# A delta-rule head on one core: N from PSUM in one step, later sums and roots, earlier convolution

## The chip, the cores and the metric

One core of a Trainium2 chip runs the whole kernel. Engines: TensorE (PE, its weight loads PEld), VectorE (DVE), ScalarE (ACT), GpSimd (POOL), SyncE (SP, DMA issue). The metric is device time in microseconds.

## The reference, cut to what matters

Two layers over x of 4 x 256 x 256; each adds an attention part and a feed-forward part to x. The second layer's attention is a gated delta rule: for each of 16 key heads (with two value heads each) q, k and v are projected, go through a causal convolution of four taps and a silu, q and k are normed, and then

```python
def step(state, inp):
    q_t, k_t, v_t, b_t, d_t = inp
    state = state * d_t[..., None, None]
    Sk = jnp.einsum('bhi,bhij->bhj', k_t, state)
    delta = (v_t - Sk) * b_t[..., None]
    state = state + jnp.einsum('bhi,bhj->bhij', k_t, delta)
    o = jnp.einsum('bhi,bhij->bhj', q_t, state)
    return (state, o)
...
y = o * jax.nn.silu(zz)
y = y * jax.lax.rsqrt(jnp.mean(y * y, axis=-1, keepdims=True) + 1e-06) * norm_w
out = jnp.einsum('btv,ov->bto', y.reshape(B, T, VDIM), W_out)
```

## The kernel before, in words

The first layer (`layer0_phase`) is not touched. `layer1_phase` computes the delta rule in chunks of 128 tokens: 4 batches of 2 chunks, for 2 value heads v. Within a chunk the step is a triangular system; its matrix N = -(k k^T) with decay is inverted by doubling blocks, in six levels (2, 4, 8, 16, 32, 64). The 16 heads run one after the other, unrolled, and the order of the work on each engine is written out by hand, in each engine's own `body`, with semaphores between the engines. An engine executes its queue in order, so a wait holds up all that stands behind it. In a head (the wiring of `body`):

- **Begin.** TensorE transposes v (L770), projects two quarters of the gate z (L746), multiplies keys with keys and queries for four batches (`products`, L783 and L784; two banks in turn, so batch b waits until DVE and ScalarE have read batch b - 2), and runs twelve matmuls of the next head's projection (L729). ScalarE copies v (L1106), takes tanh of z (L1099), copies query products, scaled by the reciprocal of the key sums (`copy_qk`, L1124 and L1125), and squares the head before's y (`square_y`, L1169) for its norm. DVE (`matrices`) scales the key products and takes out the upper part with the table strict3 (L1346, L1348, into kk), multiplies by the decay per value head (L1353, into N), and sums the squared y (`sum_y`, L1421). POOL multiplies decays by query products (`decayed`, L1637) for two batches, then scales the head before's y (`scale_y`, L1629), then does the other two. At the end of the begin ScalarE takes the roots of the key sums (`key_norm`, L1094, with a table load for Sqrt) and of y's (`root_y`, L1173), and rounds N (L1131).
- **Inversion** (`invert`). DVE puts the pairs into TT (L1365), TensorE transposes TT (L821), ScalarE copies that to T (L1136). Then each level for each v: a corner on TensorE (L796), a masked copy of it to X on DVE (L1372), two products, a grow (L806, L810), on TensorE, and two copies back, T (L1144) and TT (L1148), on ScalarE. Between them, by lists named fill, stand pieces of the next head (projections L729, convolution inputs L1077 and L1078, convolution steps L1318, tanh L1083 with a table load, silu gates L1324) and of the head before (transposes of y L892, copies L1178, output projection L903, additions L1406). `key_norm` releases POOL to scale v (L1652, L1654); then POOL adds a negative identity to N (L1660) and masks the next head's decays (L1623).
- **Residual phase**: for two chunks three rounds of apply (L846), copy (L1154, L1159, L1393), residual (L858) and sum (L1388), with the rest of the next head's convolution (lists mid and end), its squares (L1088), key sums (L755) and `guard` (L1335 to L1339) between.
- **Outputs** (L879 to L881) and gating (`gate_o`, L1415).

Of the kernel before, what the change touches and what calls it, by code (L numbers as in the profile page):

```python
# [15 lines left out]
ALU = mybir.AluOpType  # L16
# [3 lines left out]
P = 128  # L20
B, S, D = 4, 256, 256
T = B * S
NT = T // P
# [536 lines left out]
def layer1_phase(nc, xnT, acc, y, ident, tabs, a, norm_w, g_dram, psum, cleared):  # L560
# [9 lines left out]
    with ExitStack() as ctx:  # L570
# [10 lines left out]
        knorm = m.sb("d_knorm", [P, NT])  # L581
        krec = m.sb("d_krec", [P, NT])
        qeps = [m.sb(f"d_qeps{k}", [P, NT]) for k in range(2)]
# [4 lines left out]
        th = yT  # L588
# [9 lines left out]
        with ExitStack() as early:  # L598
# [24 lines left out]
        kk = [m.sb(f"d_kk{k}", [P, 3, P]) for k in range(2)]  # L623
        qk = [m.sb(f"d_qk{k}", [P, 3, P]) for k in range(2)]
# [7 lines left out]
        ysq = m.sb("d_ysq", [P, NT, P])  # L632
# [11 lines left out]
                 "conv_step sil_done kss_done krec_done kk_done n_done p_done plain_done tt1_done xp_done sz_done "  # L644
# [71 lines left out]
        def _(pe):  # L716
# [16 lines left out]
            def project_z(slot, i, n):  # L733
# [3 lines left out]
                elif n == 2:  # L737
                    pe.wait_ge(s["kss_done"], i * 2 + 2)
                else:
                    pe.wait_ge(s["kss_done"], i * 2 + 1)  # L740
# [32 lines left out]
            def products(i, b):  # L773
# [4 lines left out]
                else:  # L778
                    pe.wait_ge(s["kk_done"], i * 4 + b - 1)
# [7 lines left out]
            def invert(i, fill):  # L787
# [26 lines left out]
                for v in range(2):  # L814
                    pe.wait_ge(s["tt1_done"], i * 2 + v + 1)
                    pb = psum[5 + 2 * v][:, :].bitcast(BF16)
                    if v == 0:
                        pe.wait_ge(s["qk_done"], i * 4 + 4)
                        pe.wait_ge(s["kk_done"], i * 4 + 4)
# [224 lines left out]
            for n in range(4):  # L1044
# [4 lines left out]
                else:  # L1049
                    pe.wait_ge(s["kss_done"], 2)  # L1050
# [18 lines left out]
        def _(act):  # L1069
# [20 lines left out]
            def key_norm(i):  # L1090

                act.wait_ge(s["kss_done"], i * 2 + 1)
# [25 lines left out]
            def copy_qk(i, b):  # L1118
                act.wait_ge(s["kk_ready"], i * 4 + b + 1)
                if b >= 2:  # L1120
                    act.wait_ge(s["p_done"], i * 8 + 2 * (b - 2) + 2)
                act.wait_ge(s["krec_done"], i + 1)
                ps = psum[5 + 2 * (b % 2)][:, 0:3 * P].rearrange("p (c t) -> p c t", c=3)
                act.activation(qk[b % 2][:, 0:2, :], ps[:, 0:2, :], ACT.Copy, scale=krec[:, 2 * b:2 * b + 1])  # L1124
                act.activation(qk[b % 2][:, 2, :], ps[:, 2, :], ACT.Copy,  # L1125
                               scale=krec[:, 2 * b + 1:2 * b + 2]).then_inc(s["qk_done"], 1)

            def invert(i, fill, start=()):
# [3 lines left out]
                for f in start:  # L1132
                    f()
# [32 lines left out]
            def square_y(i, v):  # L1166
                act.wait_ge(s["y_done"], i * 4 + 2 * v + 2)
                need(act, s["yss_done"], i * 2 + v)
                act.activation(ysq[:, :, :], y[:, :, v * P:(v + 1) * P], ACT.Square).then_inc(s["ysq_done"], 1)  # L1169
# [17 lines left out]
            def body(j, slot, i):  # L1187
                nxt = after(j, slot, i)
                first = isinstance(i, int) and i == 0
                copy_v(i, 0)  # L1190
                tanh_z(i, 0)
                copy_v(i, 1)
                tanh_z(i, 1)
# [626 lines left out]
```

## Time and profile before

| | |
|---|---|
| median of 3 runs | 1928.41 us (1927.4 to 1929.21) |
| the profiled execution | 1928.7 us, its span 1926.8 us |
| PE busy | 1745.5 us, 91% |
| DVE busy | 1451.5 us, 75% |
| ACT busy | 1124.0 us, 58% |
| POOL busy | 731.5 us, 38% |
| one inner head, transposes to transposes | 78.67 us, PE busy 71.26 us |

The span is the time from the first to the last instruction; the rest of an execution's time lies around it. Busy time is an average over stages with different limits, so it says who could be the bound, not who is. Of the span some 640 us belong to the first layer and the start of the second, and 16 times about 78.6 us to the heads.

### The profile page before, as it was taken

How to read it: one execution, taken by the hardware profiler on the slowest of the kernel's cores; microseconds unless marked ns; L12 is line 12 of the kernel's file. 1: busy time of each engine (PE TensorE's matmuls, PEld its weight loads, DVE VectorE, ACT ScalarE, POOL GpSimd, SP SyncE). 2: the span in 40 equal slices, each digit the busy share in tenths (PEclk: the TensorE clock that was granted, in tenths of full speed). 3: DMA queues.
4: the chain of work that ended last, by engine and by line, in shares of the span. 5: the costliest groups of instructions: out<-in, count | busy, mean ns of one | idle time of the engine just before them, and what ended most of it. 6: DMA issues, size and time to landing. Idle time of an engine off the chain costs nothing.

```text
span 1926.8 us, 34411 instructions
## 1 busy us (share of the span) xinstructions
PE 1745.5 (91%) x13208; PEld 1346.4 (70%) x13208; DVE 1451.5 (75%) x2389; ACT 1124.0 (58%) x2154; POOL 731.5 (38%) x474
## 2 busy tenths in 40 slices
PE   7899999999989878989999899998898999989986
PEld 5676676767656656867778677776776777867775
DVE  7888888888764687777877777777777787777853
ACT  3353535353444556676766767667667676686752
POOL 3213122222230543371643725526347164371540
PEclk9999999999989969999999999999999999999988
DMA  3010101111032001111011010110101101101000
GB/s 134 33 63 31 63 32 62 42 52 54 10 98 71 18 1 34 37 42 34 23 34 56 24 34 23 34 56 24 34 28 51 34 24 34 55 24 34 7 2 22
DMA packets 51449, 75.44 MB, mean 39 GB/s; under 512 B 3392, under 2 KB 41792, under 8 KB 51184
## 3 DMA queue, kind: packets, MB, share of 16 engines
q1 hardware_dynamic: 51312, 73.55, 11.8%
q8 instruction: 94, 1.54, 0.3%
q14 instruction: 43, 0.35, 0.1%
HBM read 72.29 MB, written 1.25 MB: 38 GB/s over the span
## 4 chain that ended last, share of the span: by engine, by line
PE 39%; ACT 15%; DVE 11%; issue 5%; POOL 2%; ACTq 0%; POOLq 0%; DVEq 0%
PE bank L729 7%; PE bank L903 6%; PE bank L858 5%; DVE d_sil L1318 5%; PE bank L746 3%; DVE d_Rb L1388 3%; PE bank L796 2%; PE bank L806 2%; ACT d_TT L1148 2%; POOL d_dec L1637 2%; ACT d_V L1106 2%; PE bank L879 1%; PE bank L881 1%; PE bank L880 1%; PE bank L810 1%
## 5 line engine op out<-in xcount | busy, mean ns | idle before, releaser
L1637 POOL TENSOR_TENSOR d_dec<-d_dec,d_qk 128x384 f32<-128x384 f32 x128 | 162.6, 1295 | 564.1 <-DVE d_N L1353 564.1
L1318 DVE SCALAR_TENSOR_TENSOR d_sil<-d_pre,d_w,d_sil 128x1024 f32<-128x1024 f32 x192 | 301.4, 1570 | 5.0 <-ACT d_pre L1078 4.7
L729 PE MATMUL bank<-xnT,d_w 128*128 128x512 f32 x480 | 246.3, 649 | 1.8
L1372 DVE CAST_PREDICATED d_X<-tables_sb,bank 128x512 bf16<-128x512 int32 x192 | 134.4, 701 | 137.8 <-PE bank L796 125.9
L189 PE MATMUL bank<-xnT,a_w 128*128 128x512 f32 x512 | 237.7, 598 | 0.0
L1144 ACT ACTIVATE d_T<-bank 128x512 bf16<-128x512 f32 x160 | 98.3, 615 | 113.8 <-PE bank L806 111.7
L489 POOL TENSOR_TENSOR a_hidc<-a_hid,a_comb 128x512 f32<-128x512 f32 x32 | 44.4, 1387 | 293.7 <-DVE a_hid L336 293.7
L729 PEld LDWEIGHTS bank<-xnT,d_w 128*128 128x128 f32 x480 | 92.3, 209 | 83.6 <-issue 83.6
L189 PEld LDWEIGHTS bank<-xnT,a_w 128*128 128x128 f32 x512 | 91.2, 193 | 79.2 <-issue 79.2
L1629 POOL TENSOR_TENSOR x_sb<-x_sb,d_yrs 128x1024 f32<-128x1024 f32 x32 | 73.7, 2325 | 160.6 <-DVE d_yrs L1431 160.6
L858 PEld LDWEIGHTS bank<-d_W,d_N 128*128 128x128 f32 x1024 | 123.4, 194 | 14.5 <-issue 6.7
L858 PE MATMUL bank<-d_W,d_N 128*128 128x128 f32 x1024 | 129.6, 280 | 3.1 <-DVE d_W L1393 1.6
L846 PE MATMUL bank<-d_Rb,d_TT 128*128 128x128 bf16 x768 | 76.8, 223 | 59.0 <-DVE d_Rb L1388 26.8
L1623 POOL TENSOR_TENSOR d_dec<-d_dec,tables_sb 128x512 f32<-128x512 f32 x64 | 122.7, 1948 | 15.8 <-DMA d_dec<-decay_scratch 15.8
L903 PE MATMUL bank<-d_wo,d_yT 128*128 128x256 f32 x512 | 126.7, 392 | 0.9 <-ACT d_yT L1178 0.9
L746 PE MATMUL bank<-d_w,xnT 128*128 128x256 f32 x512 | 122.5, 382 | 0.0
L508 ACT ACTIVATE a_sg<-a_sm 128x384 f32<-128x384 f32 x64 | 33.0, 515 | 151.3 <-DVE a_sm L341 151.3
L1388 DVE TENSOR_TENSOR d_Rb<-d_V,bank 128x512 bf16<-128x512 f32 x128 | 86.6, 686 | 44.5 <-PE bank L858 43.5
L481 POOL TENSOR_TENSOR a_qT<-a_rot_a,a_rot_b 128x512 f32<-128x512 f32 x64 | 81.2, 1269 | 100.7 <-DVE a_rot_b L325 100.7
L1148 ACT ACTIVATE d_TT<-bank 128x512 bf16<-128x512 f32 x192 | 117.0, 609 | 3.1 <-PE bank L810 3.1
L796 PEld LDWEIGHTS bank<-d_T,d_Nb 128*128 128x128 bf16 x1536 | 66.5, 101 | 59.9 <-issue 20.0
L796 PE MATMUL bank<-d_T,d_Nb 128*128 128x64 bf16 x1536 | 81.1, 198 | 29.6 <-ACT d_TT L1148 14.8
(210 smaller groups left out, 4457.9 us busy)
## 6 DMA issues: line engine op xcount, KB each, us to landing
d_dec<-decay_scratch SPq DMA_DIRECT2D x32, 512.0 KB, 5.4
a_w<-w SPq DMA_DIRECT2D x16, 897.0 KB, 4.6
d_w<-w SPq DMA_DIRECT2D x16, 776.0 KB, 4.7
a_comb<-comb_scratch SPq DMA_DIRECT2D x16, 512.0 KB, 5.4
d_dec<-decay_scratch SPq DMA_DIRECT2D x32, 256.0 KB, 6.0
d_wo<-w SPq DMA_DIRECT2D x16, 256.0 KB, 3.0
f_w<-w SPq DMA_DIRECT2D x8, 256.0 KB, 4.2
tables_sb<-tables SPq DMA_DIRECT2D x1, 1056.0 KB, 8.7
```

Source lines behind the costliest of these rows:

```text
L189: last = pe.matmul(psum[bank][:, :], wq(slot, part, k), xnT[:, k, half * HALF:(half + 1) * HALF], start=(k == 0), stop=(k == KT - 1))
L729: last = pe.matmul(psum[bank][:, :], cols(slot, (c * KT + k) * P, P), xnT[:, k, h * HALF:(h + 1) * HALF], start=(k == 0), stop=(k == KT - 1))
L746: last = pe.matmul(psum[n][:, q * 2 * P:(q + 1) * 2 * P], xnT[:, k, t * P:(t + 1) * P], cols(slot, OZ + k * 2 * P, 2 * P), start=(k == 0), ...
L796: last = pe.matmul(psum[4 + 2 * v][:, n * 64:(n + 1) * 64], Nb[v][:, n // 2, n % 2, :], left(Tm[v][:, :, :], lv)[:, n], start=True, stop=True)
L858: last = pe.matmul(psum[5 + 2 * v][:, b * P:(b + 1) * P], N[v][:, b, 2 * c, :], Wv[v][:, b, c, :], start=True, stop=True)
L903: last = pe.matmul(psum[OUT_BANK[n]][:, q * D:(q + 1) * D], yT[v][:, t * P:(t + 1) * P], wo[slot][:, v, :], start=(v == 0), stop=(v == 1))
L1148: act.activation(right(TT[v][:, :, :], lv).rearrange("p n g w -> p (n g) w"), psum[4 + 2 * v][:, :].rearrange("p (a w) -> p a w", w=lv), A ...
L1318: dve.scalar_tensor_tensor(sil[c][:, :, :], pre[c % 2][:, :, tap:tap + S], cols(slot, OC + 4 * c + tap, 1), sil[c][:, :, :], ALU.mult, ALU ...
L1372: dve.copy_predicated(left(Xp[lv][:, v], lv), mask.unsqueeze(1).broadcast_to([P, 8, 64]).rearrange("p n (g w) -> p n g w", w=lv), psum[4 + ...
L1388: dve.tensor_tensor(Rb[v][:, :, :], V[v][:, :, c, :], psum[5 + 2 * v][:, :].rearrange("p (b d) -> p b d", b=B), ALU.add).then_inc(s["r_don ...
L1623: last = pool.tensor_tensor(g, g, tabs["future"].unsqueeze(1).broadcast_to([P, B, P]), ALU.add)
L1637: pool.tensor_tensor(g, g, qk[b % 2][:, :, :], ALU.mult).then_inc(s["p_done"], 1)
```

## The change

- `matrices`: one instruction for two thirds of a batch and one for the last third, per value head, takes the key products from PSUM, the negative reciprocal of the key sums (new tiles nkss and nkrec, made in `guard`) and the decay to N. kk and strict3 go. N's diagonal is then not zero, and POOL sets it to -1 with an affine select where it added a negative identity.
- Four qk buffers instead of two; POOL does all eight `decayed` first. TensorE's products of batches 2 and 3 wait for N of two batches before.
- The squares of y get a buffer for each value head (tile W is used), and stand behind the second `copy_qk`. The sums and the mean move from DVE's begin to behind the pairs, ahead of the first X. The key roots, the y roots and the first convolution input stand behind the T copies on ScalarE.
- The next head's tanh of channels 0 and 1 moves from level 64 to levels 16 and 32, its square of channel 0 into level 64; the tile for tanh is now that of the squares. All of convolution channel 2 and the first silu move into the inversion.

The diff, cut to its core:

```diff
-        ysq = m.sb("d_ysq", [P, NT, P])
+        ysq = [Wv[v][:, :, :, :].rearrange("p b c d -> p (b c) d") for v in range(2)]
-        th = yT
+        th = sq
-        qk = [m.sb(f"d_qk{k}", [P, 3, P]) for k in range(2)]
+        qk = [m.sb(f"d_qk{b}", [P, 3, P]) for b in range(B)]
@@ products, PE @@
-                    pe.wait_ge(s["kk_done"], i * 4 + b - 1)
+                    pe.wait_ge(s["n_done"], i * 8 + 2 * b - 2)
@@ tanh_in, ACT @@
-                need(act, s["out_ready"], (i - 1) * 4)
+                if c >= 2:
+                    act.wait_ge(s["ssq_ready"], i * 2 + c - 1)
@@ invert, ACT: the T copies now ahead of this loop @@
+                for f in start:
+                    f()
@@ body, ACT @@
-                key_norm(i)
+                start = [lambda: key_norm(i)]
                 if not first:
-                    root_y(i - 1)
+                    start.append(lambda: root_y(i - 1))
...
-                    fill[5][0].append(lambda: tanh_in(ni, 0))
-                    fill[5][1].append(lambda: tanh_in(ni, 1))
-                invert(i, fill, [lambda: conv_in(ns, ni, 0, (0,))] if nxt else ())
+                    start.append(lambda: conv_in(ns, ni, 0, (0,)))
+                    fill[3][0].append(lambda: tanh_in(ni, 0))
+                    fill[4][1].append(lambda: tanh_in(ni, 1))
+                    fill[5][1].append(lambda: square(ni, 0))
+                invert(i, fill, start)
@@ matrices, DVE @@
-                dve.scalar_tensor_tensor(kk[b % 2][:, 0:2, :], ps[:, 0:2, :], krec[:, 2 * b:2 * b + 1], strict[:, 0:2, :],
-                                         ALU.mult, ALU.mult)
...
                 for v in range(2):
                     dve.wait_ge(s["gam_done"], i * 8 + 2 * b + v + 1)
-                    dve.tensor_tensor(N[v][:, b, :, :], kk[b % 2][:, :, :], dec[slot][v][:, b, :, :],
-                                      ALU.mult).then_inc(s["n_done"], 1)
+                    g = dec[slot][v]
+                    dve.scalar_tensor_tensor(N[v][:, b, 0:2, :], ps[:, 0:2, :], nkrec[:, 2 * b:2 * b + 1], g[:, b, 0:2, :],
+                                             ALU.mult, ALU.mult)
+                    dve.scalar_tensor_tensor(N[v][:, b, 2, :], ps[:, 2, :], nkrec[:, 2 * b + 1:2 * b + 2], g[:, b, 2, :],
+                                             ALU.mult, ALU.mult).then_inc(s["n_done"], 1)
@@ body, DVE @@
+                    begin += [lambda: sum_y(i - 1, 0), lambda: sum_y(i - 1, 1), lambda: mean_y(1 - slot, i - 1)]
...
-                    for n, (li, h) in enumerate(((0, 1), (1, 0), (1, 1), (2, 1), (3, 0), (3, 1))):
-                        fill[li][h].append(cv(n // 3, n % 3))
+                    for c, n, li, h in ((0, 0, 0, 1), (0, 1, 1, 0), (0, 2, 1, 1), (1, 0, 2, 0), (1, 1, 2, 1), (1, 2, 3, 0)):
+                        fill[li][h].append(cv(c, n))
+                    fill[3][1].append(si(0))
+                    for n, (li, h) in enumerate(((4, 0), (4, 1), (5, 0))):
+                        fill[li][h].append(cv(2, n))
-                    fill[5][0].append(cv(2, 0))
-                    fill[5][1].append(si(0))
-                    mid[0], end[0] = [si(1)], [cv(2, 1)]
-                    mid[1], end[1] = [cv(2, 2)], [cv(3, 0)]
-                    mid[2], end[2] = [cv(3, 1)], [cv(3, 2)]
-                    mid[3], end[3] = [si(2)], [lambda: guard(ns, ni)]
+                    mid[0] = [si(1)]
+                    mid[1], end[1] = [cv(3, 0)], [cv(3, 1)]
+                    mid[2], end[2] = [cv(3, 2)], [si(2)]
+                    end[3] = [lambda: guard(ns, ni)]
@@ body, POOL @@
-                decayed(i, slot, 0)
-                decayed(i, slot, 1)
+                for b in range(B):
+                    decayed(i, slot, b)
...
-                        last = pool.tensor_tensor(n, n, tabs["neg_ident"].unsqueeze(1).broadcast_to([P, B, P]), ALU.add)
+                        last = pool.affine_select(n, n, pattern=[[0, B], [-1, P]], base=0, channel_multiplier=1,
+                                                  compare_op=ALU.not_equal, fill=-1.0)
```

## Rows read from the trace of the kernel before

**Rows 1.** Waits of PE, 720 to 1900 us: who, total, times, longest.
```profile
PE bank L846 <- DVE d_Rb L1388: 24.0, 48, 0.6
...
PE bank L783 <- ACT d_qk L1125: 8.1, 15, 0.5
```

**Rows 2.** Timeline of PE, one inner head's inversion: start, duration, instruction, wait before.
```profile
1458.49 1.06 PE L821 MATMUL bank<-d_identb,d_TT 128*128 128x128 bf16 x16
1460.59 0.41 PE L796 MATMUL bank<-d_T,d_Nb 128*128 128x64 bf16 x8 [1.04 <-ACT d_T L1136]
...
1462.83 3.46 PE L729 MATMUL bank<-xnT,d_w 128*128 128x512 f32 x4
1466.12 0.40 PE L796 MATMUL bank<-d_T,d_Nb 128*128 128x64 bf16 x8
...
1475.17 1.96 PE L729 MATMUL bank<-xnT,d_w 128*128 128x512 f32 x4
...
1479.48 0.40 PE L796 MATMUL bank<-d_T,d_Nb 128*128 128x64 bf16 x8
...
1482.46 0.40 PE L796 MATMUL bank<-d_T,d_Nb 128*128 128x64 bf16 x8
...
1489.28 0.40 PE L810 MATMUL bank<-d_TT,d_X 128*128 128x64 bf16 x8
...
1491.58 0.40 PE L846 MATMUL bank<-d_Rb,d_TT 128*128 128x128 bf16 x4 [1.03 <-ACT d_TT L1148]
```

**Rows 3.** Windows of the same head: window, length, busy of PE, PEld, DVE, ACT, POOL, granted clock, DMA.
```profile
1464.00:1466.00 2.00, 2.00 (x4) 0.65 (x3) 1.66 (x1) 0.00 (x0) 2.00 (x2) 0.54 0.00 0
```

**Rows 4.** Timeline of ACT, the same head, end of the begin to level 64.
```profile
1455.00 1.28 ACT L1094 ACT_TABLE_LOAD   x1
...
1456.55 2.01 ACT L1131 ACTIVATE d_Nb<-d_N 128x1024 bf16<-128x1024 f32 x2
1458.46 0.67 ACT L1077 ACTIVATE d_sil<-bank,d_w 128x512 f32<-128x512 f32 x1
...
1459.51 1.93 ACT L1136 ACTIVATE d_T<-bank 128x1024 bf16<-128x1024 bf16 x2
1461.32 0.70 ACT L1077 ACTIVATE d_sil<-bank,d_w 128x512 f32<-128x512 f32 x1
...
1462.87 0.61 ACT L1148 ACTIVATE d_TT<-bank 128x512 bf16<-128x512 f32 x1
...
1477.90 0.59 ACT L1148 ACTIVATE d_TT<-bank 128x512 bf16<-128x512 f32 x1
...
1488.55 1.06 ACT L1083 ACTIVATE d_yT<-d_sil 128x1024 f32<-128x1024 f32 x1
```

**Rows 5.** Groups of DVE by line and shape, 800 to 1920 us: busy, mean ns, idle before.
```profile
L1353 DVE TENSOR_TENSOR d_N<-d_kk,d_dec 128x384 f32<-128x384 f32 x112 | 57.5, 555 | 1.9
L1421 DVE TENSOR_REDUCE d_yss<-d_ysq 128x8 f32<-128x1024 f32 x30 | 36.4, 1213 | 1.5 <-ACT d_ysq L1169 1.5
L1346 DVE SCALAR_TENSOR_TENSOR d_kk<-bank,d_krec,tables_sb 128x256 f32<-128x256 f32 x56 | 26.8, 479 | 8.2 <-PE bank L784 8.2
L1348 DVE SCALAR_TENSOR_TENSOR d_kk<-bank,d_krec,tables_sb 128x128 f32<-128x128 f32 x56 | 19.2, 343 | 0.0
```

**Rows 6.** Timeline of POOL, the same head.
```profile
1467.38 5.94 POOL L1637 TENSOR_TENSOR d_dec<-d_dec,d_qk 128x384 f32<-128x384 f32 x4
...
1481.94 4.95 POOL L1660 TENSOR_TENSOR d_N<-d_N,tables_sb 128x512 f32<-128x512 f32 x4
```

**Rows 7.** Timeline of DVE: the inversion, the residual phase, and the last head's gating.
```profile
1473.31 2.10 DVE L1318 SCALAR_TENSOR_TENSOR d_sil<-d_pre,d_w,d_sil 128x1024 f32<-128x1024 f32 x1
...
1496.18 1.28 DVE L1318 SCALAR_TENSOR_TENSOR d_sil<-d_pre,d_w,d_sil 128x1024 f32<-128x1024 f32 x1
...
1901.86 0.69 DVE L1415 TENSOR_TENSOR x_sb<-d_gated,bank 128x512 f32<-128x512 f32 x1 [0.65 <-PE bank L881]
```

**Rows 8.** Timeline of ACT behind the last head.
```profile
1904.05 1.06 ACT L1169 ACTIVATE d_ysq<-x_sb 128x1024 f32<-128x1024 f32 x1 [3.09 <-DVE d_yss L1421]
```

More of the change, by code:

```diff
@@ L1049, in _ @@
                 else:
-                    pe.wait_ge(s["kss_done"], 2)
+                    pe.wait_ge(s["kss_done"], 3)
                     pe.wait_ge(s["pre_done"], 8)
@@ L1190, in body @@
                 copy_v(i, 0)
+                copy_v(i, 1)
                 tanh_z(i, 0)
-                copy_v(i, 1)
                 tanh_z(i, 1)
+                copy_qk(i, 0)
                 tanh_z(i, 2)
+                copy_qk(i, 1)
                 if not first:
-                    square_y(i - 1, 0)
-                copy_qk(i, 0)
-                if not first:
-                    square_y(i - 1, 1)
-                copy_qk(i, 1)
+                    for v in range(2):
+                        square_y(i - 1, v)
                 tanh_z(i, 3)
@@ L1225, in body @@
                     conv_in(ns, ni, 3)
-                    square(ni, 0)
                 next_w(i, 0, 1)
@@ L1356, in invert @@
-            def invert(i, fill):
+                    g = dec[slot][v]
[3 more added lines that the diff above has]
+                                             ALU.mult, ALU.mult).then_inc(s["n_done"], 1)
+            def invert(i, fill, begin=()):
@@ L1366, in invert @@
                                         N[v][:, :, 0:3:2, 1::2]).then_inc(s["tt1_done"], 1)
+                for f in begin:
+                    f()
                 for li, lv in enumerate(LEVELS):
@@ L1420, in sum_y @@
                 dve.wait_ge(s["ysq_done"], i * 2 + v + 1)
-                dve.tensor_reduce(yss[:, v, :], ysq[:, :, :], X, ALU.add).then_inc(s["yss_done"], 1)
+                dve.tensor_reduce(yss[:, v, :], ysq[v], X, ALU.add).then_inc(s["yss_done"], 1)
             def mean_y(slot, i):
@@ L1461, in body @@
                 matrices(i, slot, 0)
-                if not first:
-                    sum_y(i - 1, 0)
                 gate_z(i, 2)
-                matrices(i, slot, 1)
-                if not first:
-                    sum_y(i - 1, 1)
-                matrices(i, slot, 2)
-                if not first:
-                    mean_y(1 - slot, i - 1)
-                matrices(i, slot, 3)
+                for b in range(1, B):
+                    matrices(i, slot, b)
                 fill = [([], []) for _ in LEVELS]
                 mid, end = [[] for _ in range(6)], [[] for _ in range(6)]
+                begin = []
+                if not first:
+                    begin += [lambda: sum_y(i - 1, 0), lambda: sum_y(i - 1, 1), lambda: mean_y(1 - slot, i - 1)]
                 fill[0][0].append(lambda: gate_z(i, 3))
                 if not first:
-                    fill[0][0].append(lambda: inverse_y(i - 1))
+                    fill[0][1].append(lambda: inverse_y(i - 1))
+                    for n, (li, h) in enumerate(((4, 0), (4, 1), (5, 0), (5, 1))):
+                        fill[li][h].append(lambda n=n: add_out(i - 1, n))
                 if nxt:
@@ L1496, in body @@
                     fill[4][0].append(f_moments)
-                invert(i, fill)
+                invert(i, fill, begin)
                 if first:
@@ L1645, in body @@
                         scale_y(i - 1, v)
-                decayed(i, slot, 2)
-                decayed(i, slot, 3)
                 pool.wait_ge(s["knorm_done"], i + 1)
@@ L1721, in build @@
         layer0_phase(nc, x, xnT, acc, tables, col, a, norm_w, comb_dram, psum, cleared)
-        tabs = {n: col(n) for n in ("pair", "strict3", "levels", "future", "neg_ident")}
+        tabs = {n: col(n) for n in ("pair", "levels", "future")}
         layer1_phase(nc, xnT, acc, x, ident, tabs, a, norm_w[:, 0:1], g_dram, psum, cleared)
```

46 lines of the change are left out of this document (18 added, 28 removed).

## The prediction, made before the result was known

> **What bounds the kernel now.** I read the page first: TensorE is by far the busiest engine, in all slices of the span. So a head can win only what TensorE idles or runs slowly, and an engine that gets less work shortens nothing by itself. The waits of TensorE over the fifteen heads 1 to 15 [rows 1] say on whom it waits: the reader is to divide each total by 15. It is 0.54 us a head for the fourth key product and 1.6 us in some three waits of 0.5 us for the residual sums. The timeline of TensorE in one inner head [rows 2] gives the places. I count t from the start of that head's transposes (1458.49). The first corner starts at t = 2.10, after a wait of 1.04 for the T copy; the projection of the second key half takes 3.46 us where the same four matmuls take 1.96 us later; the corner of level 1 starts at 7.63, that of level 4 at 20.99, the last grow at 30.79 and the second apply at 33.09. The windows [rows 3] explain the 3.46: the granted clock was 0.54 in that stretch, right after that first wait.
>
> The queue of ScalarE [rows 4] is the second thing: between begin and level 4 it is the engine with the least slack, as every level needs four of its copies.
>
> **Part 1, the begin.** N costs DVE 0.479 + 0.343 + 2 x 0.555 = 1.93 us a batch now, 2 x (0.479 + 0.343) = 1.64 after, taking the one-step form at the price of the nearest row, which also reads PSUM, a column and one SBUF tile [rows 5]. The two sums (2 x 1.21) leave the begin as well. So DVE ends 4 x 0.29 + 2.4, some 3.5 us earlier. That buys little: after the products TensorE runs twelve matmuls for the next head, and the transposes queue behind these. What TensorE gains is the wait before the fourth product: the second square waited for the first sum, and the copy of qk stood behind it on ScalarE. With its own square buffers and the copies ahead of the squares this goes. The new wait of the later products, for N of two batches before, holds up the whole TensorE queue if it is late; two batches at 1.64 and one gate of 0.68 end about 0.4 us before TensorE gets there. **-0.54 a head**. In the begin POOL now runs eight decayed products in a row, and the two copies of the pairs meet the last of them. With a product of 1.48 (5.94 / 4, [rows 6]) ahead of each they come 3 us later than they could. At that price the pairs still end before the transposes, and the sums that follow end just as the first corner's result lands. I take 0, with up to 0.3 the other way.
>
> **Part 2, ScalarE at the start of the inversion.** The T copies no longer stand behind a convolution input, so the first can start at about t = 0.7 (half of the transposes' 1.06 and a signal) instead of 1.02, and the corner follows 0.3 us earlier. But behind them now stand, ahead of the first T and TT copies: the table load 1.28, the two roots (1456.55 - 1455.00 - 1.28 = 0.3) and the first convolution input (1459.51 - 1458.46 = 1.05) [rows 4]. From the second input to the end of TT now it is 1462.87 + 0.61 - 1461.32 = 2.16. So with 1.95 for the T copies TT of level 0 ends at 0.7 + 1.95 + 1.28 + 0.3 + 1.05 + 2.16 = 7.4 instead of 5.0. Level 1's corner waits for it: 7.45 against 7.63. The delay of 2.4 us is thus covered by the projection at the slow clock; if that cover is gone (full clock), TensorE just waits there instead, until the same time. **0 a head**.
>
> **Part 3, the first tanh.** Load 1.28 and tanh 1.06 move from level 5 into level 3, ahead of T and TT. There TT ends at 1478.49 now, and level 4's corner starts at 1479.48 [rows 2, 4]: 0.99 of slack for 2.34. **+1.35 a head** at that corner, and all behind it.
>
> **Part 4, the end of the inversion.** Now 33.09 - 30.79 = 2.30 lie between the last grow and the second apply, because two tanhs sit between the copies. Without them it is the way through one copy, 0.43 + 0.60 + 0.05 = 1.1 (an estimate: the first part is the lag from a grow to its copy). The square in their place falls in TensorE's last projection. **-1.2 a head**.
>
> **Part 5, more convolution in the inversion.** Two steps and a gate move out of the residual phase. They gain nothing there: its waits of 0.5 us are the way through one DVE sum, and sums do not wait for a convolution then [rows 1]. They cost where they land, as POOL works without a pause from the normalization to the masks. A step took 1.28 in the residual phase beside an idle POOL, but 2.10 beside POOL's scaling [rows 7]: it waited for the instruction that POOL was in.
> By the Trainium skill (SBUF — State Buffer, section Who interferes with whom) a DVE instruction with two SBUF inputs and a GpSimd instruction that reads SBUF shut each other out for a whole instruction; it speaks against moving convolutions here. By that rule a step beside POOL takes longer, and the trace agrees with 2.10 against 1.28. By it the one-step N, with one SBUF input, is free of this; no row of before shows that.
> TensorE takes 1489.28 - 1482.46 = 6.8 us from the second corner of level 4 to the last grow [rows 2]. DVE must do in that time a lag of 0.55, three X at 0.6, two additions at 0.6, two steps at 1.2 and 0.1 of signals, 6.05 in all: 0.75 to spare without a wait. Each step may wait 0 to 1.24, one POOL add [rows 6]: so the last grow comes 0 to 2.48 - 0.75 = 1.7 late. Both steps come behind POOL's start or neither, by phase; I take one full wait, 1.24 - 0.75: **+0.5 a head**. With no wait for either step the whole sum would be -7, with a full one for both +17; the two are rivals below.
>
> **Part 6, the rest.** The diagonal by select has no row. The add in its place takes 4.95 / 4 = 1.24 [rows 6]. Cheaper, it gains nothing of itself, as nobody waits for POOL there now; dearer, it could be several times the add, as a pass with a test for each element. I take 1.24. Four of POOL's products (5.94 us, [rows 6]) have moved ahead of it, so it may take 1.24 + 5.94 / 4 = 2.7 us each before POOL is later than now. By the Trainium skill (GPSIMD Engine Reference, section 4.1 Engine selection) a one-input operation runs at roughly line rate there; that would make it cheaper than the add, and no run shows it yet. The two extra tiny operations of the guard (about 0.3 together) fall under a projection of TensorE: 0. The shorter table (512 columns less) lands before anyone waits: 0. No other DMA moves. Once: in the last head no projections cover the pairs; they come earlier, but now meet eight products on POOL and then have the two sums ahead of the first X: 0. Head 0 has no sums to lose: 0, by 2 either way. At the end the second square waited for the first sum until 1904.05 [rows 8]; now it can start when its y is there, at 1901.86 + 0.69 [rows 7]: -1.5.
>
> **The sum.** -0.54 + 0 + 1.35 - 1.2 + 0.5 = +0.11 a head, for the 14 heads that have one before and one behind them: +1.5. Once -1.5. Together 0. The profiled execution took 1928.7 us (span 1926.8), 0.3 above the median of 1928.41: **1929**, no change. I call within 0.2% (3.9 us) no change; a measurement of this kernel tells no less.
>
> **Rivals.**
> Faster: the convolutions of levels 4 and 5 find POOL between instructions, or done. Part 5 is then 0, a head -0.39: 14 x -0.39 - 1.5 = -7, **1922**. For it: the waits are a matter of phase. Against: POOL has the diagonals and masks to do just then.
> Slower, by the same pair: a step comes each time just behind POOL's start. Part 5 is 1.7, a head +1.31, +18.3 - 1.5: **1945**. It decides from the point where DVE's last X comes later than TensorE's last projection.
> Slower by the clock: the new wait before level 1's corner (1.8 us, if the projection runs at full clock) has the low clock follow it as the waits of before had [rows 3], now under the projection of level 2, with no cover: 3.46 - 1.96 = 1.5 a head, +21 on the forecast: **1950**.
> Slower by the select: at 3.5 us each, 4 x 0.8 past what POOL has in hand, 3.2 a head if the masks or the residuals then wait, +45: **1974**.
> That the change does not do what it says: the sums and roots do move out of the begin, and N does lose its middle tile; there is no such case.
>
> **How the numbers follow.** Forecast 0.42, of which 0.28 within 3.9 us, 0.10 above and 0.04 below, since part 5 slides between its ends and head 0 by 2; faster rival 0.30; slower by the port 0.16; by the clock 0.07; by the select 0.05. Faster 0.30 + 0.04 = 0.34, no change 0.28, slower 0.10 + 0.16 + 0.07 + 0.05 = 0.38. The range 1916 to 1946 takes in both ends of part 5, with 4 us below for head 0 and the begin, and leaves out the last two rivals and some. The likeliest case alone: 1923 to 1937.
>
> **What would show it.** Right: no wait of TensorE at the fourth product; level 1's corner waiting for a TT copy of ScalarE; a wait of over 1 us for TT at level 4's corner; at the second apply half a microsecond or less; steps of 1.5 to 2.4 us in the inversion. Wrong: level 4's corner without a wait, the last X ahead of the last projection by a margin, selects over 2.7 us, or a clock below 1 under level 2's projection.

## The result and the profile after

The changed kernel takes **1923.46 us** (median of ten runs, 1922.52 to 1924.69), the kernel before beside it 1927.74 (ten runs): a ratio of 0.9979 (95% interval 0.9969 to 0.9989), 4.3 us or 0.21% faster. The forecast was 1929, no change, with a range of 1916 to 1946: the time lies in the range, on the faster side, just past the 3.9 us that the text set for "no change" (the interval reaches to both sides of that bound). The profiled execution has a span of 1921.3 us (1926.8 before).

First the waits of TensorE in the stretch of [rows 1], 720 to 1900 us (total, times, longest). Lines moved by one: corner L797, first grow L807, second apply L847, TT copy L1149.

```profile
PE bank L797 <- ACT d_TT L1149: 45.3, 38, 1.7
PE bank L807 <- DVE d_X L1375: 24.4, 37, 2.2
PE bank L847 <- DVE d_Rb L1391: 24.0, 48, 0.6
```

The wait of the fourth product (8.1 us, [rows 1]) is gone from the list, and a new first row stands on top: 45.3 us in which corners wait for a TT copy of ScalarE. TensorE's busy time fell by 13.2 us (1745.5 to 1732.3), but the span by 5.5 only: most of what was won at the clock, below, became a wait.

The same inner head as in [rows 2], t from its transposes at 1454.83 (start, duration, instruction, wait before):

```profile
1454.83 1.06 PE L822 MATMUL bank<-d_identb,d_TT 128*128 128x128 bf16 x16
1456.56 0.41 PE L797 MATMUL bank<-d_T,d_Nb 128*128 128x64 bf16 x8 [0.67 <-ACT d_T L1135]
...
1458.62 1.96 PE L730 MATMUL bank<-xnT,d_w 128*128 128x512 f32 x4
1462.29 0.40 PE L797 MATMUL bank<-d_T,d_Nb 128*128 128x64 bf16 x8 [1.70 <-ACT d_TT L1149]
...
1477.27 0.39 PE L797 MATMUL bank<-d_T,d_Nb 128*128 128x64 bf16 x8 [1.13 <-ACT d_TT L1149]
...
1487.38 0.41 PE L811 MATMUL bank<-d_TT,d_X 128*128 128x64 bf16 x8
```

The first corner comes at t = 1.73 (2.10 before), the projection behind it runs in 1.96 us where it took 3.46, and level 1's corner comes at t = 7.46 (7.63): it waits out what the projection won. Level 4's corner comes at 22.44 (20.99), the last grow at 32.55 (30.79), and the second apply at 1488.48, t = 33.65 (33.09). From there to the outputs a head takes 23.57 us (23.85), and from the outputs to the next transposes 20.95 (21.73). The whole head takes 78.17 where it took 78.67.

| stretch of an inner head | forecast | measured |
|---|---|---|
| outputs to transposes (Part 1) | -0.54 | -0.78 |
| transposes to level 4's corner (Parts 2, 3) | +1.35 | +1.45 |
| level 4's corner to last grow (Part 5) | +0.5 | +0.31 |
| last grow to second apply (Part 4) | -1.2 | -1.20 |
| second apply to outputs (Part 5) | 0 | -0.28 |
| sum | +0.11 | -0.50 |

Over the thirteen periods from head 1's transposes to head 14's the mean is 78.19 us against 78.56: -4.75 in all. The period into the last head gains 2.39, the time up to head 1 gains 0.67, and what follows the last transposes loses 2.31: together -5.5, as the spans say. Three things make up that loss, and one of them is a gain: the first X of the last head now stands behind the sums (its grow waits 2.24 us instead of 0.93), the second square starts 1.46 earlier behind its y, as forecast, and the last output projection ran in 9.26 us instead of 7.14, at a granted clock of 0.77 over its length against 1.00.

### The profile page after: what moved, and what is told of

It reads as the page before. It is cut to its first block, busy times and chain, and to the rows that moved or that the text cites. A ratio compares the mean times of both kernels' runs of the same rounds, so it can differ in the third digit from the quotient of the medians.

```text
span 1921.3 us, 34390 instructions
## 1 busy us (share of the span) xinstructions
PE 1732.3 (90%) x13208; PEld 1336.4 (70%) x13208; DVE 1451.4 (76%) x2421; ACT 1128.5 (59%) x2154; POOL 695.9 (36%) x474
## 4 chain that ended last, share of the span: by engine, by line
PE 45%; ACT 12%; DVE 12%; issue 3%; DVEq 0%; ACTq 0%
PE bank L730 8%; PE bank L859 6%; PE bank L747 6%; DVE d_sil L1318 5%; PE bank L904 3%; PE bank L784 3%; DVE d_Rb L1391 2%; DVE d_X L1375 2%; ACT d_TT L1149 2%; PE bank L880 1%; PE bank L881 1%; PE bank L882 1%; PE bank L771 1%; PE bank L785 1%; PE bank L972 1%
## 5 line engine op out<-in xcount | busy, mean ns | idle before, releaser
L1635 POOL TENSOR_TENSOR d_dec<-d_dec,d_qk 128x384 f32<-128x384 f32 x128 | 139.1, 1117 | 628.5 <-DVE d_N L1354 628.5
L1318 DVE SCALAR_TENSOR_TENSOR d_sil<-d_pre,d_w,d_sil 128x1024 f32<-128x1024 f32 x192 | 334.4, 1742 | 26.3 <-ACT d_pre L1079 26.0
L730 PE MATMUL bank<-xnT,d_w 128*128 128x512 f32 x480 | 231.1, 615 | 0.0
L1149 ACT ACTIVATE d_TT<-bank 128x512 bf16<-128x512 f32 x192 | 117.3, 611 | 37.2 <-PE bank L811 37.2
L730 PEld LDWEIGHTS bank<-xnT,d_w 128*128 128x128 f32 x480 | 85.5, 193 | 73.7 <-issue 73.3
L797 PE MATMUL bank<-d_T,d_Nb 128*128 128x64 bf16 x1536 | 80.9, 198 | 61.8 <-ACT d_TT L1149 51.7
L797 PEld LDWEIGHTS bank<-d_T,d_Nb 128*128 128x128 bf16 x1536 | 64.7, 101 | 96.3 <-ACT d_T L1145 71.5
L1621 POOL TENSOR_TENSOR d_dec<-d_dec,tables_sb 128x512 f32<-128x512 f32 x64 | 110.0, 1749 | 15.7 <-DMA d_dec<-decay_scratch 15.7
L847 PE MATMUL bank<-d_Rb,d_TT 128*128 128x128 bf16 x768 | 74.6, 223 | 44.1 <-DVE d_Rb L1391 28.1
```

What stands on the lines that cost most here:

```text
L730: last = pe.matmul(psum[bank][:, :], cols(slot, (c * KT + k) * P, P), xnT[:, k, h * HALF:(h + 1) * HALF], start=(k == 0), stop=(k == KT - 1))
L797: last = pe.matmul(psum[4 + 2 * v][:, n * 64:(n + 1) * 64], Nb[v][:, n // 2, n % 2, :], left(Tm[v][:, :, :], lv)[:, n], start=True, stop=True)
L1149: act.activation(right(TT[v][:, :, :], lv).rearrange("p n g w -> p (n g) w"), psum[4 + 2 * v][:, :].rearrange("p (a w) -> p a w", w=lv), A ...
L1318: dve.scalar_tensor_tensor(sil[c][:, :, :], pre[c % 2][:, :, tap:tap + S], cols(slot, OC + 4 * c + tap, 1), sil[c][:, :, :], ALU.mult, ALU ...
L1621: last = pool.tensor_tensor(g, g, tabs["future"].unsqueeze(1).broadcast_to([P, B, P]), ALU.add)
L1635: pool.tensor_tensor(g, g, qk[b][:, :, :], ALU.mult).then_inc(s["p_done"], 1)
```

## The experiments

t and stretches are those of the table. Unless said otherwise the base is the changed kernel. A head is a typical inner one, transposes to transposes; the changed kernel's is 78.17.

**e1, the square buffers alone, on the kernel before.**

```diff
-        ysq = m.sb("d_ysq", [P, NT, P])
+        ysq = [Wv[v][:, :, :, :].rearrange("p b c d -> p (b c) d") for v in range(2)]
...
-                need(act, s["yss_done"], i * 2 + v)
```

> The kernel before with one part of the change alone: a square buffer for each value head, so that the second square no longer waits for the first sum (all orders stay as before, two qk buffers, N in two steps). My theory: TensorE's wait ahead of the fourth key product goes, and with it 0.54 us of printed wait and some 0.2 us in which the pipeline of matmuls drains and fills again: 0.7 to 0.8 a head in the stretch from the outputs to the next transposes (21.73 before, 20.95 in the changed kernel), and 1.5 at the tail: 1927.7 - 14 x 0.75 - 1.5 = 1915.7. By the prediction's own term of 0.54: 1918.7. Rival, the order of copies and squares was needed as well: the copy of qk still stands behind both squares (1.0 each), the wait stays at about 0.5 and only the tail gains: 1926. Rival, the begin gains but the inversion gives it back, as its length hangs on ScalarE: 1926, with the stretch from transposes to second apply longer by 0.7.

Measured: 1931.32, ratio 1.0027 (1.0015 to 1.0038). The begin did get shorter, from 21.73 to 21.14, but transposes to second apply got longer by as much, from 33.05 to 33.66. TensorE:

```profile
1458.62 0.41 PE L796 MATMUL bank<-d_T,d_Nb 128*128 128x64 bf16 x8 [1.62 <-ACT d_T L1136]
```

By its mechanism the last rival held: the wait of 1.04 for the T copy [rows 2] became 1.62. ScalarE reaches that copy only after the products, the table load, the roots and the rounding of N, and this chain had not moved. Taken alone, Part 1's term is worth nothing. (One head of the profile took 80.47 us: the projection behind its second apply ran in 3.20 us instead of 1.94, at a granted clock of 0.58. Whether the other runs have such a head is not known.)

**e10, e1 and Part 2 on the kernel before**: e1's edit, and in ScalarE's `invert` the T copies ahead of the loop over `start`, with `key_norm`, `root_y` and the convolution input in it.

> The kernel before with the square buffers of e1 and with Part 2 of the change: the key roots, the roots of y and the first convolution input behind the T copies. In e1 the begin gained 0.6 a head and the wait for the T copies grew from 1.04 to 1.62 and gave it back. My theory: those copies stood behind the table load and the roots on ScalarE, so with these behind them the first corner waits 0.7 as in the changed kernel, and the gain stays: 78.0 a head instead of 78.6, 1927.2 - 14 x 0.6 - 1.5 = 1917.5 (1914 to 1921). Rival, N in two steps comes too late for it, as ScalarE rounds N ahead of the T copies: the first corner keeps a wait of 1.2 or more and the gain is 0.2 a head at most, 1923 to 1927. Rival, the roots behind the T copies cost in level 1 what the corner wins, as no projection at low clock covers them any more: 1926.

Measured: 1929.52, ratio 1.0005 (0.9996 to 1.0014). The first corner waits 0.67, as in the changed kernel; seven heads take 77.9 us (78.6 before), but the others took 78.2 to 78.6, one 80.44, and head 0's period grew by 1.1, so the profile's span is the same as before. The mechanism is as I thought in the heads that ran at 77.9; in the time no gain shows. In the head of 80.44 a convolution step takes 3.03 us on DVE and the grow behind it waits 1.77 for its X; what lengthens the others stays open.

**e2, the tanhs back in level 64.**

```diff
-                    fill[3][0].append(lambda: tanh_in(ni, 0))
-                    fill[4][1].append(lambda: tanh_in(ni, 1))
-                    fill[5][1].append(lambda: square(ni, 0))
+                    fill[5][0].append(lambda: tanh_in(ni, 0))
+                    fill[5][1].append(lambda: tanh_in(ni, 1))
...
                     conv_in(ns, ni, 3)
+                    square(ni, 0)
...
-                    fill[3][1].append(si(0))
+                    fill[5][1].append(si(0))
```

> The changed kernel with the tanh of channels 0 and 1 (and its table load) back in level 64, the square of channel 0 back behind the convolution inputs and the first silu back in level 64: Parts 3 and 4 of the prediction undone. By the prediction's terms (1.35 at level 4's corner, 1.2 at the end): the wait of 1.13 ahead of level 4's corner goes and the second apply's wait grows from 0.47 to 1.03: -0.15 a head, 1921.4. By what the two traces measure (1.45 and 1.2): -0.25 a head, 1920. Rival, level 4's corner was late because of the delay that level 1 handed on, and not because of the tanh: the corner keeps a wait of about 1 and the end loses its 1.2: +1.2 a head, 1940.

Measured: **1907.37**, ratio 0.9899 (0.9884 to 0.9914): 16 us faster than the changed kernel, and none of the three theories. Level 4's corner came without a wait, at t = 21.11, but the end did not get longer. ScalarE in e2, and below it the same place in the kernel before:

```profile
1472.11 1.28 ACT L1085 ACT_TABLE_LOAD   x1
1473.41 1.06 ACT L1085 ACTIVATE d_sq<-d_sil 128x1024 f32<-128x1024 f32 x1
1474.37 0.58 ACT L1149 ACTIVATE d_TT<-bank 128x512 bf16<-128x512 f32 x1
```

```profile
1487.26 1.28 ACT L1083 ACT_TABLE_LOAD   x1 [1.00 <-PE bank L903]
```

Before, the load waited 1.00 us for L903, the last output projection, since the tanh wrote the tile yT that this projection reads. In e2 tanh has another tile, starts without a wait right behind the TT copy, and is done when the last grow needs ScalarE: the second apply still waits only 0.47. So the tile, and not the place, had made the long end.

**e9, the tile alone, on the kernel before.**

```diff
-        th = yT
+        th = sq
...
-                need(act, s["out_ready"], (i - 1) * 4)
+                if c >= 2:
+                    act.wait_ge(s["ssq_ready"], i * 2 + c - 1)
```

> The kernel before with one part of the change alone: the tanh of channels 0 and 1 stays in level 64, but writes the tile of the squares, so that it no longer waits until the last output projection of the head before has read yT. My theory: in the kernel before the table load waited for that projection (1.00 us idle), and this wait, not the place of the tanhs, made the 2.30 us between the last grow and the second apply. So this alone brings the stretch from transposes to second apply from 33.05 to about 31.9: 15 x -1.1 = -16.5, 1910.5 (1908 to 1913). Rival, the prediction's Part 4: the end gets short only when the tanhs leave level 64: 1927.

Measured: **1910.88**, ratio 0.9906 (0.9891 to 0.9922): 17.3 us from two small edits, four times what the whole change gained. The last grow and the second apply are 1.32 us apart instead of 2.30. In nine inner heads the second apply comes at t = 31.25, in five at 32.1. In the five the first projection takes 3.3 to 3.7 us, in the nine 1.96, as it did in one inner head of the kernel before. Like against like, a head gains 0.9 with the slow projection and 0.7 with the fast one: by an estimate from the periods that is 11.5 of the 15.7 us that the thirteen periods gained. The other 4 are heads whose projection now runs at full clock, and why there are more of them is not shown. The rival, the prediction's Part 4, said 1927.

**e3, two convolution steps back in the residual phase.**

```diff
-                    for n, (li, h) in enumerate(((4, 0), (4, 1), (5, 0))):
-                        fill[li][h].append(cv(2, n))
-                    mid[0] = [si(1)]
-                    mid[1], end[1] = [cv(3, 0)], [cv(3, 1)]
-                    mid[2], end[2] = [cv(3, 2)], [si(2)]
-                    end[3] = [lambda: guard(ns, ni)]
+                    fill[5][0].append(cv(2, 0))
+                    mid[0], end[0] = [si(1)], [cv(2, 1)]
+                    mid[1], end[1] = [cv(2, 2)], [cv(3, 0)]
+                    mid[2], end[2] = [cv(3, 1)], [cv(3, 2)]
+                    mid[3], end[3] = [si(2)], [lambda: guard(ns, ni)]
```

> The changed kernel with two steps of convolution channel 2 back in the residual phase (its lists as before; the first silu stays in level 16): Part 5 undone. My theory now: in the residual phase one of these steps stands ahead of a residual sum, so the stretch from the second apply to the outputs goes back from 23.57 to 23.85 us, and the levels 4 and 5 gain back the 0.3 by which the last grow slipped: 0 a head within 0.15, 1923.5 (1921.5 to 1925.5). Rival, the prediction's Part 5: the residual phase loses nothing, the inversion gains 0.5 a head: 1916.5. Rival, only the residual phase moves: +0.28 a head, 1927.4.

Measured: 1920.77, ratio 0.9969 (0.9958 to 0.9981, which meets the changed kernel's interval), 78.08 a head. Second apply to outputs went back to 23.85, and the inversion gained 0.36. DVE in the residual phase of e3, then of the changed kernel:

```profile
1494.32 1.27 DVE L1318 SCALAR_TENSOR_TENSOR d_sil<-d_pre,d_w,d_sil 128x1024 f32<-128x1024 f32 x1
1495.51 1.27 DVE L1391 TENSOR_TENSOR d_Rb<-d_V,bank 128x512 bf16<-128x512 f32 x2
```

```profile
1495.49 0.69 DVE L1391 TENSOR_TENSOR d_Rb<-d_V,bank 128x512 bf16<-128x512 f32 x1
1496.38 0.69 DVE L1391 TENSOR_TENSOR d_Rb<-d_V,bank 128x512 bf16<-128x512 f32 x1 [0.21 <-PE bank L859]
```

A sum with a wait of 0.21 for TensorE ahead of it was ready for its input; two sums back to back behind a convolution step were late. So one of the steps did hold up a residual sum, and Part 5 is a trade of 0.28 there against 0.36 in the inversion.

**e5, the key roots and the first convolution input ahead of the T copies.**

```diff
@@ invert, ACT, between the rounding of N and the T copies @@
+                for f in ahead:
+                    f()
...
-                start = [lambda: key_norm(i)]
+                ahead, start = [lambda: key_norm(i)], []
...
-                    start.append(lambda: conv_in(ns, ni, 0, (0,)))
+                    ahead.append(lambda: conv_in(ns, ni, 0, (0,)))
```

> The changed kernel with the key roots (with their table load) and the first convolution input ahead of the T copies, in the 2.8 us in which ScalarE idles there; the roots of y stay behind the T copies. Part 2 said that these 2.4 us behind the T copies cost nothing, as level 1's corner would come at t = 7.45 against 7.63. My theory: against a projection at full clock they cost the wait of 1.70 ahead of level 1's corner, in full: without them TT of level 0 ends at about t = 5.0, the corner follows the projection at t = 5.6, and the levels behind it keep their distances: -1.7 to -1.85 a head, 1898. Rival, ScalarE gives it back: it works almost without a pause up to level 4, so the corners of levels 2 to 4 wait for it instead: 0 to -0.6 a head, 1915 to 1923. Rival, the clock: a wait moves to the first corner (T copies late) and the projection after it runs at the low clock again, 3.46 instead of 1.96: -0.3 a head, 1919.

Measured: 1917.18, ratio 0.9945 (0.9931 to 0.9958), 77.9 a head. Level 1's corner no longer waits (t = 5.60), but by level 4's corner 1.2 us are left of the 1.86, and the last grow waits 1.01 for an X. DVE:

```profile
1471.82 1.25 DVE L1326 SCALAR_TENSOR_TENSOR d_sil<-d_sq,d_sil 128x1024 f32<-128x1024 f32 x1 [0.99 <-ACT d_sq L1085]
...
1480.97 2.33 DVE L1320 SCALAR_TENSOR_TENSOR d_sil<-d_pre,d_w,d_sil 128x1024 f32<-128x1024 f32 x1
```

The size is the first rival's, but its account is not whole. The first silu on DVE waits 0.99 for the late tanh, yet the X behind it (at 1473.45) waits 0.38 for TensorE, so DVE is not behind there. The last X comes late because of the third step ahead of it: that starts at t = 29.28, before GpSimd's masks end (30.53), and takes 2.33; in the changed kernel it starts at 30.62, as they end, and takes 1.27.

**e7, e2 and e5 together.**

> The changed kernel with the edits of two runs before this one together: both tanhs and the first silu back in level 64 (e2: 77.18 us a head instead of 78.19), and the key roots and the first convolution input ahead of the T copies (e5: 77.89). In e5 level 4's corner came 1.2 us earlier than in the changed kernel, but the last grow then waited 1.01 us for DVE's X. My theory: DVE, with all of convolution channel 2 in the inversion beside POOL, is now the bound at the end of the inversion, so the two gains don't add: 76.9 a head, 1903.5 (1900 to 1907). Rival, TensorE and ScalarE still set the pace, and the gains add: 77.18 - 1.2 = 76.0 a head, 1891.

Measured: **1889.14**, ratio 0.9795 (0.9782 to 0.9809). The two edits alone gained 16 and 6 us, together 34. My theory that DVE had become the bound fell: the three steps ahead of the last X, 1.75, 2.23 and 2.33 us in e5, take 1.48, 1.32 and 2.33 in most heads of e7, and that X starts at t = 29.33 instead of 31.54. The first silu no longer stands ahead of them; whether its absence shortens them or where they fall among GpSimd's instructions, no run separates. Nine of the thirteen inner periods are 75.7 us, four 77.1: in these the projection behind the first corners took 3.2 to 3.6 us instead of 1.96 (granted clock 0.55 in one of the four).

**e8, e7 with the edit of e3** (the first silu in level 64).

> As e7, and two convolution steps of channel 2 back in the residual phase, so that DVE's lists are those of the kernel before. If DVE bounds the end of the inversion in e7 (my theory), taking two steps of 1.3 to 2.3 us out of it frees 0.8 to 1.2 a head there against 0.28 lost in the residual phase: 76.2 a head, 1893 (1889 to 1897). Rival, TensorE and ScalarE set the pace in e7 already: then e8 is slower than e7 by 0.28 less the 0.36 that the inversion gained in e3: the same as e7 within 2 us.

Measured: 1887.81, ratio 0.9789 (0.9775 to 0.9802), the same as e7 within 2 us: the rival.

**e13, e8 with a convolution input of channel 1 moved on ScalarE** from the first half of level 1 to the second half of level 0 (level 0 is that of blocks of 2):

```diff
-                    for c, h, li, half in ((0, 1, 0, 0), (1, 0, 1, 0), (1, 1, 1, 1), (2, 0, 3, 0), (2, 1, 3, 1)):
+                    for c, h, li, half in ((0, 1, 0, 0), (1, 0, 0, 1), (1, 1, 1, 1), (2, 0, 3, 0), (2, 1, 3, 1)):
```

> As e8, with the first convolution input of channel 1 one half level earlier on ScalarE, where ScalarE idles 1.5 us or more ahead of a T copy of level 0; in e7 and e8 it stands ahead of the copies that the first corner of level 2 waits for (0.74 us). My theory: that wait goes, -0.5 a head, 1881 (1878 to 1885). Rival, GpSimd's scaling of y, which the transposes of y next to that corner wait for already (0.30), or DVE's X takes its place: 1886 to 1888.

Measured: 1886.07, ratio 0.9791 (0.9776 to 0.9806). The corners' waits for TT fell from 10.4 us in e8 to 2.2, and the waits of L807 for X rose from 28.1 to 34.7: the rival. It, e8 and e7 can't be told apart; all three beat both kernels by about 2%.

**e6, each select twice** (POOL waits for its first pass; the diagonal stays as it was).

```diff
+                    last.then_inc(s["sel_done"], 1)
+                    pool.wait_ge(s["sel_done"], i * 2 + v + 1)
+                    for c in (0, 2):
+                        n = N[v][:, :, c, :]
+                        last = pool.affine_select(n, n, pattern=[[0, B], [-1, P]], base=0, channel_multiplier=1,
+                                                  compare_op=ALU.not_equal, fill=-1.0)
```

> The changed kernel with each of the four selects of the diagonal done twice (the second finds the diagonal set and changes nothing), 3.4 to 4.4 us more on GpSimd in each head. The prediction's Part 6: the select may take up to 2.7 us before GpSimd is later than in the kernel before; the masks then end at about 1489.5 on the inner head's clock, where the first decay that needs them starts at 1494.2: 0, 1923.5. Rival: DVE's steps that now run behind the masks, the third step of channel 2 (1.27 us) ahead of the last X and the gate behind it, again run beside GpSimd and take up to 2.3: the last grow comes 0.5 to 1.0 late, 1931 to 1937.

Measured: 1929.44, ratio 1.0002 (0.9993 to 1.0011), 4.4 us over the changed kernel by the ratios. Of the thirteen inner periods eight are 78.1 to 78.2 us, five 79.1 to 79.2. In one of the five, first DVE and then TensorE:

```profile
1490.54 2.33 DVE L1318 SCALAR_TENSOR_TENSOR d_sil<-d_pre,d_w,d_sil 128x1024 f32<-128x1024 f32 x1
1492.79 0.68 DVE L1375 CAST_PREDICATED d_X<-tables_sb,bank 128x512 bf16<-128x512 int32 x1
```

```profile
1493.53 0.41 PE L811 MATMUL bank<-d_TT,d_X 128*128 128x64 bf16 x8 [1.01 <-DVE d_X L1375]
```

GpSimd's masks now end behind that step, which takes 2.33 instead of 1.27. It does so in every head; in the eight the two steps before it take 1.28 each and make up for it, in the five 1.7 and 2.2. So the rival held in five of thirteen: GpSimd's time has a price through DVE although nobody waits for GpSimd.

**e11, the two sums and the mean ahead of the pairs on DVE**: in DVE's `invert` the loop over `begin` stands ahead of the pairs.

> The changed kernel with the two sums and the mean of the head before ahead of the pairs on DVE, as in the kernel before, where they stood in the begin. The prediction's Part 1 said that DVE's earlier end (3.5 us) buys little, as the transposes queue behind twelve matmuls: then 0, 1923.5. My theory: the pairs end 1.4 us before the second half of the transposes could start, and 2.5 us more on DVE make that half, and with it the second T copy, about 1.0 late; ScalarE's queue up to level 1's corner shifts with it: 0.6 to 1.0 a head, 1932 to 1938. Rival, ScalarE waits for the pairs of neither, as its first T copy needs the first half only: 0 to 0.3 a head.

Measured: 1926.21, ratio 0.9986 (0.9977 to 0.9995). Inner heads are unchanged (78.18); the period into the last head, where no projections stand ahead of the transposes, took 77.90 instead of 75.40. My theory fell, and the prediction's "buys little" holds for the inner heads.

**e12, one more instruction of the N form per batch**, into a spare tile, ahead of the first N.

```diff
+                    if v == 0:
+                        dve.scalar_tensor_tensor(spare[:, b, :, :], ps[:, 0:2, :], nkrec[:, 2 * b:2 * b + 1],
+                                                 g[:, b, 0:2, :], ALU.mult, ALU.mult)
```

> The changed kernel with one more instruction of the 128x256 form per batch on DVE, into a spare tile, ahead of N's first: 0.39 to 0.48 us a batch, more than the two-step N cost (0.29 a batch). It asks what the one-step N is worth in the changed kernel. My theory: nothing, as DVE idles 1.06 us ahead of the third batch and the pairs have 1.4 us in hand: 1923.5 (1922 to 1925). Rival, TensorE's third and fourth products now wait for N of two batches before: 0.3 to 0.8 a head, 1928 to 1935.

Measured: 1926.35, ratio 0.9989 (0.9980 to 0.9998), whose interval meets that of the changed kernel; in the profile 0.08 a head and 1.4 in the period into the last head. Nearly the first theory, whose range ended at 1925: in the inner heads the one-step N is worth next to nothing.

## Why the prediction was off, point by point

The forecast was no change, and the kernel became 4.3 us faster. The step that failed is Part 5's "They gain nothing there", a term put at nothing that measured -0.28 a head; with it two sizes were off, the wait in Part 5 and the term of Part 1.

**Part 1: the mechanism was right, the size too small.** The term took the printed wait, 0.54. Gone with it are 0.78, as a wait in a row of matmuls delays the next start by more than is printed. In the kernel before the fourth product starts 1.36 us after the second half of the third; from half to half without a wait, as in the changed kernel, it is 0.65. Timeline of TensorE, kernel before:

```profile
1529.26 0.60 PE L783 MATMUL bank<-d_sil 128*128 128x256 f32 x2
...
1530.62 0.67 PE L783 MATMUL bank<-d_sil 128*128 128x256 f32 x2 [0.54 <-ACT d_qk L1125]
```

That is 0.71 of the 0.78; the square buffers alone bring 0.59 of it (e1). And e1 shows that the term is not independent: without Part 2, the T copy's wait takes it back. With Part 2 seven heads of e10's profile keep it, though no gain shows in its time. The prediction added the two as if they were independent.

**Part 2: the time of level 1's corner was right (7.45 forecast, 7.46 measured), with the wait there that it named.** "0 a head" was right against the kernel before, but it hid what e5 and e7 show: the projection at full clock gives 1.5 us back, and the roots and the input behind the T copies spend them. One inner head of the changed kernel shows the cover itself: its projection took 3.48 us, the corner behind it waited only 0.17, and it came at t = 7.46 all the same.

**Part 3: right**, +1.45 with Part 2 where +1.35 was forecast, with the wait of 1.13 that was to be seen. Moving the tanhs back takes 1.33 of it away (e2).

**Part 4: the size was right (-1.20), the cause wrong.** "Because two tanhs sit between the copies" took the place for the cause. The load's row in the kernel before carries a wait of 1.00 for L903, and `tanh_in` in the diff loses just that wait; [rows 4] shows the tanh behind it, and I did not ask why it started so late. Had I, Parts 3 and 4 would have come apart as they do in e9 and e2: the tile alone takes the end from 2.30 to 1.32, and with the tanhs back level 4's corner comes 1.33 earlier and the second apply 1.0, so the move was not needed. The size came out because the way through one copy, 1.1, is what is left under either cause.

**Part 5: this is the step that failed.** "They gain nothing there ... sums do not wait for a convolution then": one of them did, by 0.28 (e3). The three waits of half a microsecond that the text read do not show it: they are as long after as before (24.0 us in 48 waits both times). It lies beside them, as 0.17 between the two applies of the third round, which run in 0.78 us before and 0.61 after and have no wait printed, and as 0.11 in the wait for ScalarE's copy behind them (0.28 before, 0.17 after). On DVE the kernel before shows it as two sums without a gap behind a step:

```profile
1497.97 1.28 DVE L1318 SCALAR_TENSOR_TENSOR d_sil<-d_pre,d_w,d_sil 128x1024 f32<-128x1024 f32 x1
1499.16 1.28 DVE L1388 TENSOR_TENSOR d_Rb<-d_V,bank 128x512 bf16<-128x512 f32 x2
```

In the inversion the steps cost 0.31 where 0.5 was forecast. The mechanism was right: of the two steps one waited (2.34 us), the other stood behind the masks (1.27), and 1.07 less the 0.75 to spare is 0.32. Only the wait was smaller than the 1.24 assumed. By the Trainium skill (SBUF — State Buffer, section Who interferes with whom) a DVE instruction with two SBUF inputs and a GpSimd one that reads SBUF lock each other out, and one with a single SBUF input stays free. The trace agrees on both: steps of 2.32 and 2.34 beside GpSimd against 1.27 behind its masks, and N in one step at 0.48 and 0.34 beside GpSimd's products, the prices of [rows 5].

**Part 6: nearly right as a cost, wrong in its reserve.** The four selects took 4.36 us (1.09 each, 1.24 assumed), and 0.6 each in the last head, where no convolution step of DVE runs beside them. By the Trainium skill (GPSIMD Engine Reference, section 4.1 Engine selection) a one-input operation there runs at roughly line rate, and against an add of 1.24, in the last head too, the trace agrees. But "up to 2.7 us each" free of charge looked only at who waits for GpSimd, and e6 costs 4.4 us with less than that, 1.9 each.

**The sum and the rivals.** 0.24 more in Part 1, 0.28 in the residual phase and 0.19 less in the inversion, against 0.10 more in Parts 2 and 3, are the 0.61 a head between +0.11 and -0.50. Over all heads the mean is -0.37, as the heads of before are not all alike (one took 77.81): thirteen heads made -4.75 and all else -0.75, where 13 x 0.11 = +1.4 and -1.4 had been forecast. The faster rival named 1922 and came near, but not by its way: it wanted steps without a wait in levels 4 and 5, and those of level 4 did wait (1.86 and 2.34). The select's rival did not occur, and of the clock's only the first half did: in seven of the fourteen inner heads a low clock follows the new wait, under the transposes of y and not under level 2's projection, and their periods are at most 0.1 longer.

## What to carry to other kernels

When an instruction leaves a bad place, ask first what it waits for there: its start time and the releaser in its own row tell whether the place or a shared tile is the price, and the tile may be had without the move. Two edits on one chain are not to be added term by term: here one only lengthened the next wait (e1), and two gave one and a half times their sum (e7). An engine for which nobody waits can still set the pace, through the engine it shuts out.

## What the runs showed of the hardware

The granted clock does not follow from the wait alone. Behind a wait of 1.04 the projection took 3.46 us at 0.54 in the head of [rows 2, 3], and 1.96 in another head of the same kernel. In e9, with 1.04 in every inner head, it took 1.96 in nine and 3.3 to 3.7 in five. Behind 0.67 in the changed kernel it took 1.96 in thirteen heads and 3.48 in one. There the low clock came later in seven heads, behind the wait of 1.70 and under the transposes of y. Windows of the changed kernel, in one of the seven (window, length, busy of PE, PEld, DVE, ACT, POOL, granted clock, DMA):

```profile
1458.00:1460.00 2.00, 2.00 (x28) 1.28 (x27) 1.35 (x4) 1.99 (x6) 0.14 (x1) 1.00 0.00 0
1464.00:1466.00 2.00, 2.00 (x26) 2.00 (x24) 2.00 (x2) 2.00 (x6) 2.00 (x2) 0.50 0.00 0
```

0.50 is the lower of the two levels, 1.2 of 2.4 GHz. In e7 the same waits (0.67 and 0.93) stand ahead of that projection in every inner head, yet in four of the fourteen it took 3.2 to 3.6 and in the others 1.96; what decides there stays open.
